# Two units of products with v issued one step of scores earlier at the end of an attention kernel

### What does this kernel compute?

```python
# per core: z is (512, 128), 16 heads of 8 columns
xn  = layernorm(z)
zn  = layernorm(xn) * ln_w + ln_b
q, k, v = split(zn @ W_qkv + b_qkv)            # per head (512, 8)
attn = softmax(q @ k.T / sqrt(8))              # per head (512, 512)
msa  = xn + concat(attn @ v) @ W_proj + b_proj
x_prev = shift_down_by_one_token(xn)
r = sigmoid((mu_r * xn + (1 - mu_r) * x_prev) @ W_r.T)
kk = square(relu((mu_k * xn + (1 - mu_k) * x_prev) @ W_k.T))
out = z + msa + r * (kk @ W_v.T)
```

### Which lines change?

Only the table of the order changes. Unit 13 is issued after the scores of step 19, and so ahead of those of step 20; unit 14 after the scores of step 20, and so ahead of those of step 21. Unit 15 stays behind step 21.

```diff
 AFTER_STEP = {
     0: ("v",), 1: ("qk",), 2: (0,), 3: (1,), 4: (2,), 5: (3,), 6: ("xn_t",), 7: (4,), 8: (5,), 9: (6,), 10: ("ffn_k",),
-    11: (7,), 12: ("ffn_r",), 13: (8,), 14: ("ffn_v",), 15: (9,), 16: (10,), 17: (11,), 18: (12,), 20: (13,), 21: (14, 15),
+    11: (7,), 12: ("ffn_r",), 13: (8,), 14: ("ffn_v",), 15: (9,), 16: (10,), 17: (11,), 18: (12,), 19: (13,), 20: (14,), 21: (15,),
 }
```

### What did one profiled run look like?

How to read it: one execution, slowest core, us unless ns; L and a number is a source line. 1 busy time by engine, 2 the same in 40 slices (tenths; PEclk the granted TensorE clock), 3 DMA queues, 4 the chain that set the end, 5 groups by cost and what they waited for, 6 DMA issues and landing times.

```text
span 45.7 us, 889 instructions; the slowest of 8 cores (44.9 to 45.7 us)
## 1 busy us (share of the span) xinstructions
PE 39.9 (87%) x330; PEld 17.7 (39%) x330; DVE 27.1 (59%) x79; ACT 33.9 (74%) x33; POOL 17.4 (38%) x28
## 2 busy tenths in 40 slices
PE   3999089995999999999999999998999979889710
PEld 3998057532752111251223118265112224177400
DVE  0017976599879999269899749504700920099430
ACT  3810044669799999999999999999999898940400
POOL 3992740499998699600000069860000000000000
DMA  0392667200000000000000000000000000000032
GB/s 0 90 182 73 33 83 261 88 0 0 0 0 0 14 0 0 0 0 0 0 7 0 0 0 0 0 0 0 14 0 0 0 0 0 0 0 0 0 151 79
DMA packets 1011, 1.23 MB, mean 27 GB/s; under 512 B 112, under 2 KB 880, under 8 KB 1008
## 3 DMA queue, kind: packets, MB, share of 16 engines
q1 hardware_dynamic: 1008, 1.19, 12.1%
HBM read 0.93 MB, written 0.26 MB: 26 GB/s over the span
## 4 chain that ended last, share of the span: by engine, by line
ACT 48%; PE 28%; DMA 7%; issue 5%; DVE 4%; POOL 2%; SPq 1%; ACTq 0%; DVEq 0%
ACT probs L383 41%; PE bank L466 8%; DMA cols_z_sb<-cols_z 7%; PE bank L451 4%; ACT probs L392 3%; PE bank L481 3%; PE bank L534 2%; PE bank L531 2%; PE bank L475 2%; ACT probs L375 2%; PE bank L562 2%; POOL rstd L319 2%; PE bank L420 2%; ACT gate L387 2%; PE bank L526 1%
## 5 line engine op out<-in xcount | busy, mean ns | idle before, releaser
L383 ACT ACTIVATE probs<-bank 128x1536 f32<-128x1536 f32 (+3 forms) x21 | 25.9, 1360 | 0.5 <-PE bank L451 0.3
L466 PE MATMUL bank<-probs,v_sb 128*32 128x512 f32 (+1 forms) x128 | 16.0, 577 | 0.0
L451 PE MATMUL bank<-q_st,k_st 32*128 32x512 f16 (+1 forms) x60 | 7.9, 370 | 0.4 <-ACT probs L383 0.2
L451 PEld LDWEIGHTS bank<-q_st,k_st 32*128 32x128 f16 x60 | 2.1, 90 | 13.8 <-ACT probs L383 11.6
L651 DVE STREAM_TRANSPOSE o_T<-bank 128x512 f32<-128x512 f32 (+2 forms) x5 | 3.0, 601 | 7.4 <-PE bank L466 7.4
L516 PE MATMUL bank<-const-float32-0.0 128*128 128x128 f32 x22 | 4.3, 367 | 0.8 <-PEq L858 0.8
L516 PEld LDWEIGHTS bank<-const-float32-0.0 128*128 128x128 f32 x22 | 4.1, 282 | 0.7 <-issue 0.7
L347 POOL TENSOR_TENSOR k_act<-k_relu 128x512 f32<-128x512 f32 x1 | 1.0, 1041 | 7.7 <-DVE k_relu L747 7.7
L466 PEld LDWEIGHTS bank<-probs,v_sb 128*32 128x32 f32 x128 | 2.6, 108 | 3.4 <-issue 3.3
L365 ACT ACTIVATE zn_T<-bank,cols_z_sb 128x128 f32<-128x128 f32 x2 | 0.9, 458 | 3.0 <-PE bank L526 3.0
L336 POOL TENSOR_SCALAR xn<-cols_z_sb,mean_var,rstd 128x128 f32<-128x128 f32 x4 | 3.1, 786 | 0.0
(11 more groups left out here) (83 smaller groups left out, 55.0 us busy)
## 6 DMA issues: line engine op xcount, KB each, us to landing
w_sb<-w_rest SPq DMA_DIRECT2D x1, 384.0 KB, 4.3
out<-y_sb SPq DMA_DIRECT2D x1, 192.0 KB, 1.9
cols_z_sb<-cols_z SPq DMA_DIRECT2D x1, 136.0 KB, 2.5
cols_z_sb<-cols_z SPq DMA_DIRECT2D x1, 128.0 KB, 3.2
w_pair_sb<-w_first SPq DMA_DIRECT2D x1, 128.0 KB, 3.4
row_sb<-rows SPq DMA_DIRECT2D x1, 128.0 KB, 4.3
out<-y_sb SPq DMA_DIRECT2D x1, 64.0 KB, 1.7
```

The source lines that it names most:

```text
L383: nc.scalar.activation(probs[:, at:at + n, wide], bank[:, first:first + n, wide], ACT.Exp, scale=EXP_SCALE, bias=-SHIFT).then_inc(s_probs, 1)
L451: mm = nc.tensor.matmul(bank[:, first + i, wide], k_st[own, g, tile(kt)], q_st[own, g, wide], start=True, stop=True)
L466: mm = nc.tensor.matmul(bank[CW * j:CW * (j + 1), at, wide], v_sb[:, kt, GH * g + j, :], probs[:, slot(GH * u + j), wide], start=kt == 0, ...
```

### How long did it take before?

| | us |
|---|---|
| time before, median of 3 runs (47.53 to 47.93) | 47.56 |
| the profiled execution's own time | 47.5 |
| its span on the slowest core, core 1 (all cores 44.9 to 45.7) | 45.7 |
| PE busy | 39.9 (87%) |
| ACT busy | 33.9 (74%) |
| DVE busy | 27.1 (59%) |
| POOL busy | 17.4 (38%) |
| exponentials of the steps, L383, x21 | 25.9 |
| products with v, L466, x128 matmuls | 16.0 |
| scores, L451, x60 matmuls | 7.9 |

### What happened to the run time?

Change in run time: +1.3%.

The changed kernel took 48.23 us (median of 16 runs, 47.95 to 49.73), against 47.73 us for the kernel before in the same rounds (16 runs, 47.48 to 49.29). The ratio is 1.0132, with a 95% interval of 1.0101 to 1.0162: slower by 0.48 to 0.77 us. The ratio and its interval leave out the executions that took over 1.5% longer than the fastest of their kernel (five of the changed kernel, two of the kernel before), the medians hold them, and without them the medians are 48.18 and 47.70 us.

A forecast was written before the change was run, and what follows sets the result against it. ScalarE's exponentials were taken to set the pace, with TensorE's order just on the path; 0.75 us more work less the 0.24 gap gave 0.51, about 0.4 with overlaps, moving the end 0.35 to 0.45 us: 47.94 us, range 47.65 to 48.20.

The forecast's parts named there:

- The mechanism: TensorE ahead of step 21's scores: unit 13 fills the 0.24 us gap, unit 14 delays those scores and the last exponentials.
- the loss: At the kernel's end: it was to move later by about 0.35 to 0.45 us, with no work removed.
- the level of 47.56 us: Whole kernel before the change: the time from which the prediction counted, 47.56 us.
- TensorE's order: Ahead of step 21's exponentials: ScalarE idles 0.19 us until step 21's scores release it, so TensorE is just on the path.
- Step 20's scores: TensorE behind unit 13: they end at about 37.77 instead of 37.30, delaying step 20's exponentials by 0.3 us.
- Step 21's scores: TensorE behind unit 14: they end at about 38.85 instead of 38.41; the last exponentials start near 38.93 instead of 38.53.
- The delay of the last exponentials: ScalarE at step 21: 0.75 us more work less the 0.24 gap gives 0.51, by pipelined overlaps about 0.4 us.
- Unit 15: TensorE behind step 21's scores: ends near 39.6, then idles until the last tile's products near 40.5 instead of 40.12.
- Everything behind the last tile's products: From the last tile's products to the end: everything behind them keeps its length.
- The strongest way to a faster time: VectorE's turning and the projection: unit 15, 0.25 us earlier, lets them end earlier and set the end, at about 47.3 us.

### Why was the prediction right in direction and too small in size?

The prediction was 47.94 us with a range of 47.65 to 48.20; the measured median was 48.23. (ScalarE takes the exponentials of the scores of one step after the other; step 21 is the last, and behind its exponentials come the last tile's products with v, the projection and two stores.)

The mechanism was right, and two terms of the sum were too small: the loss, and the level of 47.56 us to which it was added. The forecast loss was 0.38 us. The medians, 48.23 and 47.73, are 0.50 apart, and the traces show 0.46 to 0.48. The ratio of 1.0132 makes it 0.63 (0.48 to 0.77), and a second measurement with 1.0102 (1.0027 to 1.0177) makes it 0.49. The prediction gave 0.57 to a change within 1% and 0.38 to a slower time by over 1%; the first interval, 1.0101 to 1.0162, lies just above 1%, and the second holds both.

**The main cause.** The change puts a unit (the products with v of one tile of keys and four heads), which with scores behind it takes 0.78 us on TensorE, into a wait ahead of step 20's scores in which it could start only 0.32 us before they did (36.64 and 36.96), and 0.46 us are left over. TensorE works in order, so step 20's scores start at 37.42 instead of 36.96 and, with one unit between them in both orders, step 21's scores at 38.47 instead of 38.01. The last exponentials need those scores; they start at 38.99 instead of 38.53, and from there to the second store it takes as long as before. Four other orders show that what counts is when TensorE brings step 21's scores, and not the late start of step 20's exponentials. With unit 13 alone moved, and nothing between the scores of steps 20 and 21, the kernel was as fast as before (0.9998). With units 13 and 14 both between them, and step 20's exponentials as early as before, it was slower, 1.0134, and the last exponentials started 0.64 us later. With half the queries of unit 14 moved from ahead of step 21's scores to behind them, the last exponentials started 0.32 us earlier than in the changed kernel, though step 20's were as late; this is read from the traces alone, as that kernel's time, 51.48 us, went up by a wait at its very end. With units 13 to 15 all behind step 21's scores, the last exponentials started 0.30 us earlier than in the kernel before, but VectorE's turning of the last group started 0.32 us later and the time was at 1.0110.

**Point by point.**

- TensorE's order was said to be just on the path already: right. The 0.19 us that ScalarE was idle ahead of the last exponentials grew to 0.32, with 0.24 ahead of step 20's.
- Step 20's scores were to end at about 37.77 and its exponentials to start near 37.85: right, 37.76 and 37.86.
- Step 21's scores were to end at about 38.85 and the last exponentials to start near 38.93: they measured 38.87 and 38.99. The step from the end of the scores to the start of the exponentials is 0.12 us in both traces (38.41 to 38.53, 38.87 to 38.99), and the prediction took 0.08.
- The delay of the last exponentials is the first term that was mis-sized. The prediction took 0.75 us of work less a gap of 0.24, 0.51 us, and lowered it to about 0.4 for overlaps, and to 0.38 in the forecast, without a reason for the last step. It measured 0.46. Of the 0.06 us from 0.40 to 0.46, 0.02 lie in the end of step 21's scores and 0.04 in the step from there to the exponentials. Ahead of that, slips nearly cancel, and that was luck: unit 13 could start at 36.64, not only at 36.72, but a unit with scores behind it takes 0.78 us, not half of the 1.50 us of two in a row, and scores of 0.34 and 0.40 us were entered with 0.30 and 0.33.
- Unit 15 was to end near 39.6, and what TensorE had done earlier to become idle time: right, 39.66, with 0.92 us idle before the last tile's products.
- Everything behind the last tile's products was to keep its length: right on the path, 3.54 us from the last tile's products to the second store in both.
- The strongest way to a faster time was that unit 15, done earlier, lets VectorE and the projection end earlier. VectorE did start earlier, and it was worth nothing. Its turning of the last group started 0.18 us earlier and its last instruction was only 0.21 us late instead of 0.46, but the stores set the end: from the second of them to the end of the span it is 2.0 to 2.1 us in both kernels. With unit 13 alone moved, the turn started 0.26 us earlier and the time stayed the same.
- The level is the other term that was off: the prediction counted from 47.56 us, the median of three runs. In the sixteen runs behind the result the kernel before took 47.73, so 0.17 us of the 0.29 us between 47.94 and 48.23 are no effect of the change. What remains, 0.12 us, is the 0.38 us loss against the 0.50 us between the medians. A range whose upper end stood 0.64 us above the old median left too little for both, 0.17 and 0.50.

One ratio says 0.63 and the other 0.49 us, where the traces hold 0.46 to 0.48. The second interval holds the traces' value; the lower end of the first, 0.48, only just does. The runs don't decide whether some 0.1 us come from elsewhere.

### What carries over to other kernels?

When an engine that works in order has a short wait, compare the piece that is to fill it with the wait: what is left over delays all that stands behind it in the queue, and a piece of 0.78 us in a wait of 0.3 cost 0.46 where that queue fed the critical engine. In these orders the feeding work had to come just in time: the two ends of the scale, units 13 and 14 both between the scores of steps 20 and 21 (1.0134) and units 13 to 15 all behind those of step 21 (1.0110), both lost, the first by ScalarE's wait and the second by VectorE's. And a late start on the critical engine is a loss only if the next one is late too: unit 13 alone made ScalarE wait 0.24 us and cost nothing that could be measured, because TensorE then brought step 21's scores 0.32 us earlier than before (1.91 instead of 2.23 us after the start of step 18's exponentials).

### What did the runs show of the hardware?

- The price of a unit, the products of four heads with v, depends on what follows it. It takes 0.65 us when the next products are of the same shape (three units ahead of the last tile's products took 1.96 us), and 0.78 us when scores follow, which use the array in the other way (32 rows by 128 columns, where the products with v use 128 by 32). Two units and then scores took 1.43 us (0.65 + 0.78). Half the queries of a unit and then scores took 0.47 us, close to 0.33 + 0.13. By this estimate each change from products with v to scores cost about 0.13 us. By the Trainium skill (TensorEngine Tiling (Array Packing), Tiling Modes) a change of tiling mode drains TensorE; the 0.13 us agree with a cost of that kind, but no run here takes the change of mode away by itself.
- Halving the heads of a unit saved 0.01 us, halving its queries 0.31 us. The heads' products run side by side, so leaving out two of four saves nothing.
- With one unit cut in two by queries, TensorE's program has four more matmul instructions (905 records instead of 889), and at the end of the program SyncE waited 3.2 us for TensorE's sequencer instead of 0.2; the kernel took 51.48 us. With the unit cut in two by heads, which adds no instruction, the wait stayed at 0.2. The cause stays open. The Trainium skill (Runtime: NRT & Kernel Launch, Instruction fetch mechanics) says that a taken branch to an instruction outside the pages at hand has to wait for a fetch from memory. TensorE's program ends with a branch over a long block that normally is skipped; that the four instructions moved its target out of reach is a guess that no run here tests. The counts on the two instruction queues don't settle it: they are three and three packets on all eight cores with the wait, but also on core 5 of the changed kernel, which waited 0.2.
